# Banded attention on one core: value products for four heads at once, scores on halves of the array, and the loop over tiles without a loop

### Which function is being tuned?

```python
# per batch row, head and block n of W = 128 queries; S = 2048, Dh = 16
kwin = jnp.concatenate([kp[:, :, :-2], kp[:, :, 1:-1], kp[:, :, 2:]], axis=3)   # 384 keys: the block and its neighbours
vwin = jnp.concatenate([vp[:, :, :-2], vp[:, :, 1:-1], vp[:, :, 2:]], axis=3)
scores = jnp.einsum('bhnqd,bhnkd->bhnqk', qb, kwin) * scale                     # scale = 1 / sqrt(256)
mask = (jnp.abs(kpos - qpos) <= W) & (kpos >= 0) & (kpos < S)
scores = jnp.where(mask[None, None], scores, jnp.float32(-1e+30))
attn = jax.nn.softmax(scores, axis=-1)
out = jnp.einsum('bhnqk,bhnkd->bhnqd', attn, vwin)
...
return out @ Wout + bout
```

### Which lines change?

- The value products go by four heads (two pairs) instead of two, each head in its own 32 columns of the array, the four in turn for each block of keys.
- The query stack has no zeros: a head's score product reads its own 48 partitions (0 to 47 or 64 to 111). For the transposed scores each head of a pair has its own product, 128 wide instead of 256 for both, over its 48 partitions and a row of its own for the negated maximum, and its own PSUM bank. The zeroing of both stacks goes; a second copy of the valid row is loaded.
- The loop over tiles is written out for all 32 tiles on every engine.
- On TensorE the transposed scores of a pair are issued ahead of the scores of tile t + 2, and some small pieces move to another pair.

```diff
@@ -610,14 +612,14 @@
 
         RING = 4
         ks = sb("ks", [P, RING, PAIRS, 3 * P], F16)
-        qz = sb("qz", [P, RING, PAIRS, 2, P], F16)
+        qs = sb("qs", [P, RING, PAIRS, P], F16)
         vs = sb("vs", [P, 2, 3, H, VW], F32)
         masks = sb("masks", [P, 2, 3 * P], BF16)
         hh = sb("hh", [P, 2, D], F32)
         mx = sb("mx", [P, 2, H], F32)
         mT = sb("mT", [H, P], F16)
         junk = sb("junk", [P, 2, 3 * P], BF16)
-        probs = sb("probs", [P, 4, 3, 2, P], F32)
+        probs = sb("probs", [P, 4, 2, 3, P], F32)
         oT = sb("oT", [P, 4 * P], F32)
         att = oT[:, 0:D]
         rcp = sb("rcp", [P, H, 1], F32)
...
@@ -666,46 +667,39 @@
 
             return i + (u + n) // RING, (u + n) % RING
 
-        def over_tiles(eng, step, peeled=1):
-
-
-
-
-            for t in range(peeled * RING):
+        def over_tiles(step):
+
+            for t in range(TILES):
                 step(t // RING, t % RING, t)
-            with eng.Fori(peeled, TILES // RING - 1) as i:
-                for u in range(RING):
-                    step(i, u, i * RING + u)
-            for u in range(RING):
-                step(TILES // RING - 1, u, TILES - RING + u)
 
         def known(t, n):
 
             return not isinstance(t, int) or 0 <= t + n < TILES
 
-        def flat_pt(p):
-
-            return psum[:].rearrange("p b n -> p (b n)")[:, (2 + 2 * (p % 2)) * 512:(2 + 2 * (p % 2)) * 512 + 3 * 2 * P]
+        def scores_t_banks(p):
+
+            return psum[:, 2 + 2 * (p % 2):4 + 2 * (p % 2), 0:3 * P]
 
         @block.sync
         def _(sp):
             def load(i, u):
 
                 t = i * RING + u
-                wait(sp, s_pv, (t - RING) * PAIRS + PAIRS)
+                wait(sp, s_pv, (t - RING) * QUADS + QUADS)
                 at = t * P + (t // NB) * 2 * P
 
                 for a in range(2):
                     for to, parts in ((0, 2), (2, 1)):
-                        sp.dma_start(ks[a * 64 + to * DH:a * 64 + (to + parts) * DH, u, :, :],
+                        sp.dma_start(ks[a * HALF + to * DH:a * HALF + (to + parts) * DH, u, :, :],
                                      k.k_stack[a, 0:parts * P, bass.ds(at, 3 * P)].rearrange("(r p) t -> r p t", p=PAIRS))\
                           .then_inc(s_stack[u], 16)
                     for to, parts in ((0, 1), (1, 2)):
-                        sp.dma_start(qz[a * 64 + to * DH:a * 64 + (to + parts) * DH, u, :, a, :],
+                        sp.dma_start(qs[a * HALF + to * DH:a * HALF + (to + parts) * DH, u, :, :],
                                      k.q_stack[a, 0:parts * P, bass.ds(t * P, P)].rearrange("(r p) t -> r p t", p=PAIRS))\
                           .then_inc(s_stack[u], 16)
-                sp.dma_start(ks[ONES_ROW:ONES_ROW + 1, u, :, :],
-                             k.valid_row[:, :, bass.ds(at, 3 * P)]).then_inc(s_stack[u], 16)
+                for a in range(2):
+                    sp.dma_start(ks[a * HALF + MAX_ROW:a * HALF + MAX_ROW + 1, u, :, :],
+                                 k.valid_row[:, :, bass.ds(at, 3 * P)]).then_inc(s_stack[u], 16)
 
             def load_mask(i, u):
                 t = i * RING + u
...
@@ -717,7 +711,7 @@
                 t = i * RING + u
                 r = u % 2
                 at = t * P + (t // NB) * 2 * P
-                wait(sp, s_pv, (t - 1) * PAIRS)
+                wait(sp, s_pv, (t - 1) * QUADS)
                 sp.dma_start(vs[:, r, :, :, :].rearrange("p j h w -> p j (h w)"),
                              k.v_rows[bass.ds(at, 3 * P), :].rearrange("(j p) n -> p j n", p=P)).then_inc(s_vl[r], 16)
 
...
@@ -730,8 +724,9 @@
             def max_row(i, u):
                 t = i * RING + u
                 wait(sp, s_mT, t + 1)
-                sp.dma_start(qz[ONES_ROW:ONES_ROW + 1, u, :, :, :].rearrange("o p a t -> o (p a) t"),
-                             mT[:]).then_inc(s_mrow[u], 16)
+                for a in range(2):
+                    sp.dma_start(qs[a * HALF + MAX_ROW:a * HALF + MAX_ROW + 1, u, :, :],
+                                 mT[a * PAIRS:(a + 1) * PAIRS, :]).then_inc(s_mrow[u], 16)
 
             def store(i, u):
                 t = i * RING + u
...
@@ -758,16 +753,12 @@
                 load_residual(i, u)
 
             for t in range(3):
-                sp.wait_ge(s_zero, t + 1)
-                sp.wait_ge(s_zq, t + 1)
                 load(0, t)
                 load_mask(0, t) if t < 2 else None
             load_values(0, 0)
             max_row(0, 0)
             load_mask(0, 2)
-            sp.wait_ge(s_zero, RING)
-            sp.wait_ge(s_zq, RING)
-            over_tiles(sp, body)
+            over_tiles(body)
             for u in (RING - 2, RING - 1):
                 store(TILES // RING - 1, u)
             for u in range(1, RING):
...
@@ -803,9 +792,9 @@
 
                     held(pool, k.s_passed, (s_exp, t * PAIRS + p + 1))
                     pr = probs[:, p % 4, :, :, :]
-                    g_.affine_select(out=pr[:, 0, :, :], in_=pr[:, 0, :, :], compare_op=ALU.is_ge, fill=0.0, base=0,
+                    g_.affine_select(out=pr[:, :, 0, :], in_=pr[:, :, 0, :], compare_op=ALU.is_ge, fill=0.0, base=0,
                                      pattern=[[0, 2], [-1, P]], channel_multiplier=1).then_inc(s_sel, 1)
-                    g_.affine_select(out=pr[:, 2, :, :], in_=pr[:, 2, :, :], compare_op=ALU.is_ge, fill=0.0, base=0,
+                    g_.affine_select(out=pr[:, :, 2, :], in_=pr[:, :, 2, :], compare_op=ALU.is_ge, fill=0.0, base=0,
                                      pattern=[[0, 2], [1, P]], channel_multiplier=-1).then_inc(s_sel, 1)
                     if p == 2 and known(t, -2):
                         inv_std(t - 2)
...
@@ -867,19 +856,19 @@
                     if p == 6 and known(t, -1):
                         att_hi(t - 1)
                     wait(act, s_pt, t * PAIRS + p + 1)
-                    wait(act, s_pv, t * PAIRS + p - 3)
-                    a_.activation(probs[:, p % 4, :, :, :].rearrange("p j a t -> p (j a t)"),
-                                  flat_pt(p), ACT.Exp, scale=SCALE).then_inc(s_exp, 1)
-                    if p == 1 and known(t, -1):
+                    wait(act, s_pv, t * QUADS + p // 2 - 1)
+                    a_.activation(probs[:, p % 4, :, :, :].rearrange("p a j t -> p a (j t)"),
+                                  scores_t_banks(p), ACT.Exp, scale=SCALE).then_inc(s_exp, 1)
+                    if p == 2 and known(t, -1):
                         out_copy(t - 1)
-                    if p == 2 and known(t, -3):
+                    if p == 3 and known(t, -3):
                         x_copy(t - 3)
                     if p == 4 and known(t, -3):
                         gate_exp(t - 3)
                     if p == 5 and known(t, -2):
                         x_hi(*ahead(i, u, -2), t - 2)
 
-            over_tiles(act, body, peeled=2)
+            over_tiles(body)
             last = TILES // RING - 1
             att_copy(TILES - 2)
             out_copy(TILES - 1)
...
@@ -896,19 +885,17 @@
         @block.vector
         def _(dve):
             v_ = nc.vector
-            for u in range(RING):
-                v_.memset(qz[:, u, :, :, :].rearrange("p q a t -> p (q a t)").bitcast(F32), 0.0).then_inc(s_zq, 1)
             v_.memset(psum[:, 6, :], 0.0).then_inc(s_po, 1)
 
             def maxima(i, u, t, s):
-                r = u % 2
+                r, col = u % 2, (s % 2) * PAIRS + s // 2
                 if s == 0:
                     wait(dve, s_mask[r], (i * 2 + u // 2 + 1) * 16)
                     wait(dve, s_mtr, t - 1)
 
                 held(dve, k.s_passed, (s_sc, t * H + s + 1), (s_max, t * H + s - 1))
                 v_.tensor_tensor_reduce(out=junk[:, s % 2, :], in0=psum[:, s % 2, 0:3 * P], in1=masks[:, r, :], scale=1.0,
-                                        scalar=-3.0e38, op0=ALU.add, op1=ALU.max, accum_out=mx[:, r, s:s + 1]).then_inc(s_max, 1)
+                                        scalar=-3.0e38, op0=ALU.add, op1=ALU.max, accum_out=mx[:, r, col:col + 1]).then_inc(s_max, 1)
 
             def negate_max(t):
                 wait(dve, s_mtr, t + 1)
...
@@ -1114,10 +1101,11 @@
 
                 p, a = s // 2, s % 2
                 if s == 0:
-                    wait(pe, s_stack[u], (i + 1) * 9 * 16)
+                    wait(pe, s_stack[u], (i + 1) * 10 * 16)
                     wait(pe, s_mT, t)
                 wait(pe, s_max, t * H + s - 1)
-                nc.tensor.matmul(psum[:, s % 2, 0:3 * P], qz[0:ONES_ROW, u, p, a, :], ks[0:ONES_ROW, u, p, :],
+                rows = slice(a * HALF, a * HALF + MAX_ROW)
+                nc.tensor.matmul(psum[:, s % 2, 0:3 * P], qs[rows, u, p, :], ks[rows, u, p, :],
                                  start=True, stop=True).then_inc(s_sc, 1)
 
             def max_transpose(u, t):
...
@@ -1127,24 +1115,25 @@
             def scores_t(i, u, t, p):
 
                 if p == 0:
```

(67 more changed lines are left out.)

### What does the profiler show before the change?

One profiled execution on the slowest core, in us unless ns is written; L12 is line 12 of the kernel. 1 busy time (PEld: TensorE's weight loads), 2 busy tenths in 40 slices (PEclk: granted clock), 3 DMA queues, 4 the chain that ended last, 5 costly groups with the idle time before them and its releaser, 6 DMA issues. The chain is left out here.

```text
span 1240.7 us, 34602 instructions
## 1 busy us (share of the span) xinstructions
PE 1056.7 (85%) x9912; PEld 751.5 (61%) x9913; DVE 776.3 (63%) x2701; ACT 540.6 (44%) x967; POOL 647.9 (52%) x928
## 2 busy tenths in 40 slices
PE   0876865999999898989899992299999999999995
PEld 0333331555555555555555561289899999899995
DVE  6676766678877786778777854254454554445552
ACT  2455550455555454545555561143333443333441
POOL 6424240346555455545555573236666656666653
PEclk9778785999999998999999996599999999999998
DMA  6678774445444444444444420223233222233332
GB/s 218 203 248 271 260 264 101 95 107 108 106 99 106 94 101 90 109 89 101 111 85 107 99 54 22 69 26 52 48 51 51 44 47 49 47 51 51 47 47 27
DMA packets 151350, 122.56 MB, mean 99 GB/s; under 512 B 52489, under 2 KB 144905, under 8 KB 151116
## 3 DMA queue, kind: packets, MB, share of 16 engines
q1 hardware_dynamic: 132060, 95.23, 30.2%
q0 software_dynamic: 19200, 26.33, 11.8%
HBM read 84.05 MB, written 37.59 MB: 98 GB/s over the span
## 5 line engine op out<-in xcount | busy, mean ns | idle before, releaser
L910 DVE CUSTOM_DVE_ANT_0 junk<-psum,masks 128x384 bf16<-128x384 f32 x512 | 276.6, 550 | 73.9 <-PE psum L1120 67.9
L871 ACT ACTIVATE probs<-psum 128x768 f32<-128x768 f32 x256 | 207.4, 811 | 234.7 <-PE psum L1134 232.6
L1398 ACT ACTIVATE gel<-psum,b_col 128x256 f32<-128x256 f32 x312 | 131.1, 471 | 255.1 <-PE psum L1535 255.1
L1374 POOL DMA_INDIRECT out<-y,dst_row x78 | 158.1, 2027 | 158.4 <-DVE y L1485 139.6
L806 POOL TENSOR_SCALAR_AFFINE_SELECT probs<-probs 128x256 f32<-128x256 f32 x256 | 107.9, 422 | 252.5 <-ACT probs L871 251.3
L1146 PE MATMUL psum<-probs,vs 128*17 128x128 f32 x3072 | 218.4, 278 | 2.0 <-POOL probs L808 1.4
L1535 PE MATMUL psum<-xT_e,w 128*128 128x256 f16 x1872 | 213.0, 274 | 2.8 <-ACT xT_e L1389 2.8
L1550 PE MATMUL psum<-w,h 128*128 x1872 | 210.6, 273 | 0.0
L1120 PE MATMUL psum<-ks,qz 112*128 112x384 f16 x512 | 151.0, 346 | 68.2 <-DVE mT L915 25.3
L1535 PEld LDWEIGHTS psum<-xT_e,w 128*128 x1872 | 184.1, 98 | 25.5 <-issue 3.3
L1550 PEld LDWEIGHTS psum<-w,h 128*128 128x128 f16 x1872 | 181.6, 98 | 20.4
(11 more groups left out here) (152 smaller groups left out, 1214.4 us busy)
## 6 DMA issues: line engine op xcount, KB each, us to landing
w_in<-w SPq DMA_DIRECT2D x32, 512.0 KB, 5.6
vs<-v_rows SPq DMA_DIRECT2D x32, 408.0 KB, 4.9
ks<-k_stack SPq DMA_DIRECT2D x64, 192.0 KB
ks<-k_stack SPq DMA_DIRECT2D x64, 96.0 KB
v_rows<-v_t SPq DMA_DIRECT2D x8, 544.0 KB, 5.0
pe_xs<-pe_tab SPq DMA_DIRECT2D x32, 128.0 KB, 5.4
h_rows<-h_t SPq DMA_DIRECT2D x32, 128.0 KB, 4.4
q_stack<-qk SPq DMA_DIRECT2D x32, 128.0 KB, 2.3
```

Source lines behind the costliest of these rows:

```text
L871: a_.activation(probs[:, p % 4, :, :, :].rearrange("p j a t -> p (j a t)"), flat_pt(p), ACT.Exp, scale=SCALE).then_inc(s_exp, 1)
L910: v_.tensor_tensor_reduce(out=junk[:, s % 2, :], in0=psum[:, s % 2, 0:3 * P], in1=masks[:, r, :], scale=1.0, scalar=-3.0e38, op0=ALU.add, ...
L1374: nc.gpsimd.indirect_dma_start(k.out, bass.IndirectOffsetOnAxis(dst_row[:, u, h:h + 1], 0), y[:, u, h, :], None, compute_op=ALU.add).then_ ...
L1398: nc.scalar.activation(gel[:, u % 2, f, :], psum[:, bank, at:at + SLOT], ACT.Gelu_apprx_tanh, bias=k.b1_col[:, bass.ds(e * FC + f, 1)], sc ...
```

### How long did it take before?

| What | Value |
| --- | --- |
| Time, median of 3 runs | 1243.2 us (1237.7 to 1245.04) |
| The profiled execution's own time | 1242.41 us |
| Its span | 1240.7 us |
| Busy over the span | PE 1056.7 us (85%), DVE 776.3 (63%), POOL 647.9 (52%), ACT 540.6 (44%) |
| 300 to 400 us, in attention | PE 92.81 us, DVE 80.03, POOL 58.07, ACT 54.62; clock 1.00 of full |
| 400 to 500 us | PE 88.36 us, DVE 74.26, POOL 54.34, ACT 48.95; clock 0.95 |
| 500 to 600 us | PE 89.87 us, DVE 77.65, POOL 56.52, ACT 53.14; clock 0.98 |
| 800 to 1240 us, in the experts | PE 426.02 us, DVE 213.86 |

### What did the forecast say?

TensorE was taken to set the pace between waits, VectorE close behind. Loop's end 27 us, shorter tiles 45 us and no zeroing 3 us sum to 75 us off 1243 us; predicted 1170 us, range 1128 to 1212 us.

### What happened to the run time?

The kernel now needs 5.9% more time.

The kernel got slower: 1314.6 us median (1312.98 to 1319.99) against 1243.2 us, a ratio of 1.059 (95% interval 1.056 to 1.063), with five runs of each kernel. The profiled execution's span is 1318.2 us, 77.5 us more than before.

The account below looks back on a forecast made before the run.

Parts of the forecast that it names:

- the sum: Whole kernel: loop's end 27 us, shorter attention tiles 45 us, no zeroing 3 us, together 75 us off 1243 us.
- the strongest way to end slower: Attention: TensorE at half clock, shape switches and 24 more weight loads; 1.5 us more a tile, about 1262 us; slower 0.07.
- a tile shrinks by 1.4 us: Attention tile: packed value products and scores cut VectorE's waiting by about 1.4 us, 45 us over 32 tiles.
- a quad's 24 records: Value products on TensorE: four column groups at once take about 0.9 us a quad, 3.6 us a tile instead of 6.7.
- the six transposed scores: Transposed scores on TensorE: six half as wide that pair up take about 0.44 us, where three took 0.49 us.
- The written-out loop: End of attention's loop over tiles: branches back with cold instructions go, about 4.5 us for each of 6 rounds, 27 us.
- The zeroing: Start of the kernel: no zeroing ahead of the first loads, 3 us saved.

### Why was the prediction wrong?

**The main cause.** The two packings together take so much work off TensorE that it stands waiting between short pieces of work, for VectorE's maxima and for steps of the router, and its granted clock falls to half, 1.2 of 2.4 GHz, for most of attention: the mean from 260 to 700 us is 0.59, where before it was 0.98. When products that nobody reads were put into TensorE's idle time, and nothing was taken away, the clock there rose to 1.00 and the kernel went from 1314.6 to 1228.4 us. So the slow clock costs at least 86 us net, more than the whole loss of 71 us.

**It takes both packings.** All with the loop written out and TensorE's old order (the tile is one from the middle of attention, with TensorE's busy time in it):

| Value products | Scores | Time, us | Ratio to before | Tile, us | TensorE busy, us | Clock, 260 to 700 us |
| --- | --- | --- | --- | --- | --- | --- |
| two heads | over 112 partitions | 1219.3 | 0.982 | 16.16 | 15.12 | 1.00 |
| four heads | over 112 partitions | 1197.0 | 0.963 | 15.39 | 12.33 | 1.00 |
| two heads | row-tiled | 1198.0 | 0.965 | 15.49 | 13.95 | 1.00 |
| four heads | row-tiled | 1331.6 | 1.071 | 20.49 | 17.70 (at half clock) | 0.54 |

Each alone gains some 22 us. If they added up, the two would make about 1176 us (1219.3 - 22.3 - 21.3), and with the new order's 17.4 us about 1193 us, inside the predicted range; this is an estimate. Together they lose 112 us instead. This isn't an interaction of shapes in the array as such, since both are in the kernel with the idle time filled, which ran at a clock of 1.00. The Trainium skill, "TensorE: Matmul & The Clock Gate", Part 1 on the HAM clock gate, says that a gate sets the engine's clock by how busy it has been recently. The filled kernel agrees with that.

**The step that failed: the sum kept the full clock.** The prediction named the half clock as the strongest way to end slower, at 1.5 us more a tile on balance and about 1262 us, but gave slower a chance of only 0.07 and put the clock at nothing in its sum. The kernel after took 1314.6 us. On balance a tile went from 16.38 us to 20.17 us at a mean clock of 0.56, 3.8 us more and not 1.5. The clock's own price is higher, 4 to 5 us a tile by an estimate: 20.17 us against 15.4 to 15.7 us at full clock (worked out below). It is that high because TensorE stands in VectorE's chain: the score products for the next maxima wait in line behind value products (1.48 us a quad instead of 0.85) and output projections (1.46 us instead of 0.83). VectorE waited for scores 107.4 us in 20.5 tiles, 5.2 us a tile, where before it was 1.8. The sum itself took some 3.5 us of TensorE's 15 us of work out of a tile and shortened the tile by only 1.4 us. So it forecast two more microseconds of idle time in each tile, and it gave no reason why the clock should stay. That idle time alone didn't settle it either: with four heads at once alone a tile had 3.1 us of it, where the written-out loop alone had 1.0 us, and the clock stayed at 1.00.

**The gain at full clock is not borne out in full.** The prediction said that a tile shrinks by 1.4 us. The two packings, each alone, took a tile from 16.16 us to 15.39 and to 15.49 us, 1.44 us together if they add up. But the new order took 0.68 us back (16.84 us against 16.16 with nothing else changed), and the prediction had no term for it. No tile of the kernel after has the whole router's work and a clock of 1.00. Two estimates stand for it: 15.4 us, by adding these parts (16.16 - 1.44 + 0.68), and 15.7 us or more, from the kernel whose quads went as two pairs, which has such tiles of 16.59 us and whose four quads a tile each took 0.23 us longer (1.08 against 0.85). Against 16.38 us that is a gain of 0.7 to 1.0 us, with the written-out loop's 0.2 us in it. Of the single pieces, a quad's 24 records were put at 0.9 us and took 0.85; the six transposed scores were put at 0.44 us and took 0.34.

**The written-out loop was right in kind and counted too often.** 27 us were expected, 4.5 us for each of six rounds; with that part alone the kernel took 1219.3 us against 1241.0 us in the same session, 21.7 us less. The trace before has four long tiles and not six, 20.28, 21.02, 20.43 and 21.31 us against 16.4 us, so 4.4 us each and 17.4 us in all. They stand where ScalarE's program, whose loop starts a round later than the others', branches back too. The rest comes from the 0.2 us by which the other tiles in the loop got shorter. The waits of 7.5 us on GpSimd are gone.

**The zeroing was right.** 3 us were expected; the first transposed score starts 2.6 us earlier (212.0 against 214.6 us). With only the loop written out it still started at 214.6 us, and with the row-tiled scores, which need no zeros, at 211.8 us.

**Missed: the new order costs too.** Output transposes in pair 4 wait for the router's exponential of the same pair, in the kernel after up to 1.59 us a tile at either clock. The new order, put alone into the kernel with its loop written out, took 1236.7 us, 17.4 us more (15 us by the ratios to before, 0.994 against 0.982); there the wait is some 0.7 us a tile (17.5 us in 26 tiles). It isn't the cause of the loss: with the transposes put back to pair 5 the kernel after took 1326.3 us at a clock of 0.60, and with both packings in the wholly old order 1331.6 us.

**Left open.** What exactly lets the clock fall isn't settled, and TensorE's busy share of a tile doesn't decide it. The kernel after was busy for 11.32 of 14.97 us in its last tile at full clock and then fell to half. With the quads issued as two pairs, one behind the other, tiles with 11.88 of 16.59 us busy, a smaller share, kept 1.00, and others fell for some 3.5 us behind the 1.59 us wait for the router, though the same wait of 1.59 us stands in the tiles that kept it. With the output transposes back in pair 5 the clock fell behind waits as short as 0.67 and 0.56 us. A smaller filling that holds the clock and stands in nobody's way wasn't tried.

### What carries over to other kernels?

When TensorE isn't the only limit, count what its idle time will be after its work has been cut, not only what the cut saves: if the time saved goes into waiting for another engine, the clock may halve and cost more than the work did. Idle time is a warning and not a forecast: here 3.1 us in a tile of 15.39 us left the clock whole. Read the granted clock of the stretch first, try each saving alone, and price a fall by what stands in the other engine's chain at half speed. If products that nobody reads bring the clock back and make a kernel faster, the clock was the cost.

### What did the hardware show beyond the expected?

- Products in separate column groups gain in full up to four: 24 records in 0.85 us where 12 took 0.84. The Trainium skill, "TensorEngine Tiling (Array Packing)", Theoretical Speedup, gives up to 4x for a small dimension of 32 or less; from two heads to four these runs agree.
- The loss is not gradual. With four heads at once alone TensorE was busy for 352.16 us of 440, with row-tiled scores alone for 396.44, and both stayed at a clock of 1.00; the two together lost 112 us.
- The clock goes back and forth: with both packings in the old order the mean clock was 0.50 from 220 to 240 us, 0.85 from 260 to 280 us, and 0.50 again from 280 to 300 us.
- A branch back at the end of a round of four tiles cost 2.4 us of waiting (3.07 us against 0.67 us ahead of the same product), and behind it TensorE's pieces ran at half clock for some 3 us more (1.47 us for 12 records instead of 0.84).
